# Attention's tail reordered: routing into VectorE's waits, the last product earlier, two banks for the last transpositions

**Profiler page.** How to read it: one execution, slowest core, us unless ns; L and a number is a source line. 1 busy time by engine, 2 the same in 40 slices (tenths; PEclk the granted TensorE clock), 3 DMA queues, 4 the chain that set the end, 5 groups by cost and what they waited for, 6 DMA issues and landing times. The chain is left out here.

```text
span 400.7 us, 7645 instructions; the slowest of 8 cores (397.4 to 400.7 us)
## 1 busy us (share of the span) xinstructions
PE 357.7 (89%) x2656; PEld 214.9 (54%) x2656; DVE 286.4 (71%) x659; ACT 235.2 (59%) x628; POOL 180.2 (45%) x198
## 2 busy tenths in 40 slices
PE   8879798998899999899989988999779788899994
PEld 3253233357667677567767666766636433444432
DVE  1667969875899889999998888943757353666332
ACT  2453222724899999899979966844123463337350
POOL 2094680351493349897998559881031100110000
PEclk9999959998999999999999996999899999999997
DMA  8993300670039003801380000000000006000700
GB/s 196 347 330 95 142 1 2 181 172 2 15 94 242 7 32 114 215 0 31 101 224 5 2 2 1 2 2 2 0 0 2 0 2 160 2 0 2 180 0 21
DMA packets 12875, 29.33 MB, mean 73 GB/s; under 512 B 3460, under 2 KB 9636, under 8 KB 12324
## 3 DMA queue, kind: packets, MB, share of 16 engines
q1 hardware_dynamic: 12836, 28.83, 25.8%
HBM read 23.66 MB, written 5.16 MB: 72 GB/s over the span
## 5 line engine op out<-in xcount | busy, mean ns | idle before, releaser
L1261 ACT ACTIVATE a_e<-a_s,a_nmx 128x384 f32<-128x384 f32 x192 | 110.4, 594 | 19.8 <-DVE a_nmx L1363 18.9
L1363 DVE TENSOR_REDUCE a_nmx<-a_s 128x1 f32<-128x384 f32 x192 | 96.4, 549 | 15.5 <-PE a_s L1085 15.2
L1095 PE MATMUL a_t<-w,a_e 128*128 128x128 f32 x576 | 79.8, 276 | 0.6 <-POOL a_e L1009 0.6
L1095 PEld LDWEIGHTS a_t<-w,a_e 128*128 128x128 f32 x576 | 68.6, 142 | 7.0 <-POOL a_e L1009 1.2
L1009 POOL TENSOR_SCALAR a_e<-a_e,a_ratio 128x384 f32<-128x384 f32 x96 | 54.8, 590 | 37.7 <-DVE a_ratio L1373 37.2
L2009 ACT ACTIVATE k_gl<-k_l 128x768 f32<-128x768 f32 x36 | 27.4, 808 | 24.9 <-PE k_l L1933 24.9
L1261 ACT ACTIVATION_READ_ACCUMULATOR a_e<-a_s,a_nmx 128x1 f32 x192 | 41.6, 217 | 0.0
L1085 PE MATMUL a_s<-a_ke,a_qe 96*128 96x384 bf16 x96 | 27.1, 338 | 6.2 <-ACT a_e L1261 5.3
L1933 PE MATMUL k_l<-k_hTr,w 64*128 64x384 f32 x144 | 28.8, 513 | 2.6 <-ACT k_gl L2009 1.5
L1267 ACT COPY a_dt<-a_t 128x384 f32<-128x384 f32 x48 | 23.4, 488 | 10.9 <-PE a_t L1095 10.6
L1085 PE MATMUL a_s<-n_ke,n_qe 96*128 96x384 bf16 x96 | 25.7, 331 | 4.1 <-SPq L975 2.0
(11 more groups left out here) (391 smaller groups left out, 669.5 us busy)
## 6 DMA issues: line engine op xcount, KB each, us to landing
w<-pack_dram SPq DMA_DIRECT2D x1, 3478.0 KB, 29.2
n_scratch<-n_parts SPq DMA_DIRECT2D x12, 288.0 KB, 2.8
k_wb<-k_gates SPq DMA_DIRECT2D x8, 384.0 KB, 6.3
n_qe<-n_scratch SPq DMA_DIRECT2D x12, 192.0 KB, 3.7
n_ke<-n_scratch SPq DMA_DIRECT2D x12, 192.0 KB, 4.2
a_qe<-n_scratch SPq DMA_DIRECT2D x12, 192.0 KB, 3.6
a_ke<-n_scratch SPq DMA_DIRECT2D x12, 192.0 KB, 4.4
x_r<-x_dram SPq DMA_DIRECT2D x4, 512.0 KB, 9.7
```

Source lines behind the costliest of these rows:

```text
L1095: mm = pe.matmul(t_ps[at % 2][:, 128 * j:128 * j + 128], E[at % RING][:, m, 128 * j:128 * j + 128], W("ident"), start=(m == 0), stop=(m == ...
L1261: act.activation(E[at % RING][:, m, :], s_ps[u % 2][:, m, 0:L], ACT.Exp, bias=nmx[:, u % 4, m:m + 1], accum_out=z[n % 2][:, u, m:m + 1]).t ...
L1363: v.tensor_reduce(nmx[:, u % 4, m:m + 1], s_ps[u % 2][:, m, 0:L], AX_X, ALU.max, negate=True).then_inc(s["mx"], 1)
```

**Old kernel.**

| | before |
|---|---|
| time, median of 3 runs | 403.95 us (403.54 to 405.53) |
| profiled execution | 402.45 us |
| its slowest core, first to last instruction | 400.7 us |
| the 8 cores | 397.4 to 400.7 us |
| TensorE busy | 357.7 us (89%) |
| VectorE busy | 286.4 us (71%) |
| ScalarE busy | 235.2 us (59%) |
| GpSimd busy | 180.2 us (45%) |
| mean granted TensorE clock, slowest core | 0.965 of full speed |

**Task.**

```python
h = tokenizer(x)                    # pooled attention over 4x4 patches: 256 tokens
h = concatenate([h, txt], axis=1)   # 384 tokens
h = h + attn0(layernorm(h))         # differential attention, 8 heads, gated normalization
h = h + ffn0(layernorm(h))          # shared MLP + top two of 4 experts
h = h + attn1(layernorm(h))         # gated linear scan
h = h + ffn1(layernorm(h))          # shared MLP + top two of 8 experts
```

```python
attn = attn[:, :, 0] - lam * attn[:, :, 1]
out = einsum('bhij,bhjd->bhid', attn, v)
out = (out - mu) * rsqrt(var + eps) * ln_gamma + ln_beta
out = out.transpose(0, 2, 1, 3).reshape(b, n, H * 2 * DH)
out = out * sigmoid(x @ Wg + bg)
return out @ Wout + bout
...
gates = softmax(x @ gW + gb)
topv, topi = top_k(gates, 2)
topw = softmax(topv)
```

**Change tried.** TensorE runs the previous image's `ft` between the first expert tasks; the last attention product (`outputs`) stands behind the third expert task rather than behind the filler, the `ot` behind it and the previous image's `op` move up, 12 fillers ahead of the product and 12 at the end are gone, and 32 become 6. The last image's `ft` writes two banks of `t_ps` in place of `misc` twice. ScalarE's order follows. VectorE runs `ranks` and `top_two` between its copies, and adds the previous image's output product behind the gated normalization.

```diff
-                def task(name, c, m):
+                def task(name, c, m, bank=misc):
...
-                            mm = pe.transpose(misc[:, 128 * j:128 * j + 128],
+                            mm = pe.transpose(bank[:, 128 * j:128 * j + 128],
...
                 first_ffn(0)
+                next_task("ft", 0, n - 1)
                 first_ffn(1)
                 transposed_sum(end - 3)
+                next_task("ft", 1, n - 1)
                 outputs(B * G - 2)
                 transposed_sum(end - 2)
                 transposed_sum(end - 1)
                 first_ffn(2)
+                outputs(B * G - 1)
                 first_ffn(3)
-                next_task("ft", 0, n - 1)
-                copied(pe, end - 2)
-                keep_busy(12, 0)
-                outputs(B * G - 1)
-                next_task("ft", 1, n - 1)
+                next_task("ot", 2, n)
                 first_ffn(4)
-                next_task("ot", 2, n)
+                next_task("op", 0, n - 1)
                 first_ffn(5)
                 first_ffn(6)
-                next_task("op", 0, n - 1)
                 first_ffn(7)
-                keep_busy(32)
-                next_task("ft", 0, n)
-                next_task("ft", 1, n)
+                keep_busy(6)
+                task("ft", 0, n, t_ps[0])
+                task("ft", 1, n, t_ps[1])
                 next_task("op", 0, n)
-                keep_busy(12)
...
                 copy(end - 4)
                 first_ffn(0)
+                evac("ft", 0, n - 1)
                 first_ffn(1)
+                evac("ft", 1, n - 1)
+                act.wait_ge(s["r0_dd"], 1)
+                act.activation(r0["gate"]["ee"][:, 0], r0["gate"]["dd"][:, 0], ACT.Exp).then_inc(s["r0_ee"], 1)
                 copy(end - 2)
                 first_ffn(2)
+                output(NT * n + 2)
                 first_ffn(3)
-                evac("ft", 0, n - 1)
-                output(NT * n + 2)
-                evac("ft", 1, n - 1)
                 first_ffn(4)
                 first_ffn(5)
                 first_ffn(6)
                 first_ffn(7)
-                act.wait_ge(s["r0_dd"], 1)
-                act.activation(r0["gate"]["ee"][:, 0], r0["gate"]["dd"][:, 0], ACT.Exp).then_inc(s["r0_ee"], 1)
-                evac("ft", 0, n)
-                evac("ft", 1, n)
+                act.wait_ge(s["op_ps"], n)
+                evac("ft", 0, n, t_ps[0])
+                evac("ft", 1, n, t_ps[1])
...
                 evac("ot", 1, n)
+                ranks(v, s, "r0", 0, r0["gate"], E0, W("tie0"), True, 1)
                 copy(end - 3)
                 heads(n, EARLY)
                 copy(end - 1)
+                top_two(v, s, "r0", 0, r0["gate"], E0, True, 1)
                 evac("ot", 2, n)
                 squares(v, n, k, LATE)
                 heads(n, LATE)
-                evac("op", 0, n - 1)
                 gated_norm(v, n, k, EARLY)
+                v.wait_ge(s["ft_ps"], 2 * n)
                 gated_out(v, n, k, EARLY)
                 gated_norm(v, n, k, LATE)
                 gated_out(v, n, k, LATE)
-                ranks(v, s, "r0", 0, r0["gate"], E0, W("tie0"), True, 1)
-                top_two(v, s, "r0", 0, r0["gate"], E0, True, 1)
+                evac("op", 0, n - 1)
+                v.wait_ge(s["h"], n)
                 evac("op", 0, n)
```

More of the change, by code:

```diff
@@ L1272, in output, with evac @@
                     act.copy(oT[pair % 2][:, :], av_ps[:, 0:256]).then_inc(s["av"], 1)
-                def evac(name, c, m):
+                def evac(name, c, m, bank=misc):
                     k = m % 2
@@ L1295, in evac @@
                         act.wait_ge(s["ft_ps"], 2 * m + c + 1)
-                        act.copy(oF[:, c, :], misc[:, 0:L]).then_inc(s["ft"], 1)
+                        act.copy(oF[:, c, :], bank[:, 0:L]).then_inc(s["ft"], 1)
                 def first_ffn(i):
```

**Estimate beforehand.** The prediction took VectorE's late normalization, then TensorE's filler-padded stream, to bound the tail. Terms 4.5 + 0.9 + 1.75 = 7.1 us, less 1 us for the clock, net about 6.1 us: 397.8 us, range 396.0 to 400.4.

**After the run.** The edit saved 2.4% of the run time.

The changed kernel took 394.88 us (median of 4 runs, 394.21 to 400.97) against 403.88 us for the kernel before beside it: a ratio of 0.976, 95% interval 0.972 to 0.980. In five further runs of the same kernel, beside 15 of before, the median was 396.58 us and the ratio 0.980 (0.977 to 0.982). So the gain is about 2.2%, some 8 to 9 us, and the forecast of 6.1 us was too small. One run of the first four and one of the second five was disturbed on one die; the ratios leave them out.

The account below looks back on a forecast made before the run.

Parts of the forecast that it names:

- two limits: In attention's tail for the last image: VectorE's late start of the gated normalization, then TensorE's stream padded with filler.
- the early attention product: Last attention product ahead of filler and two expert products: VectorE's normalization estimated to start at about 274, not 278.8.
- The last transpositions 4.5 us earlier: On TensorE before the last output product: fewer fillers and less idle time put the transpositions at 279.0, 4.5 us earlier.
- Routing in VectorE's waits: Routing ranks and top two, run into VectorE's waits, should fit there and were not on the path at the end.
- The two banks 0.9 us: Two banks for the last transpositions shorten the way from them to the output product by about 0.9 us.
- The end of the tail 1.75 us shorter without the last filler: Behind the last output product: without the final filler, the next stage starts 1.75 us sooner.
- All three terms: The tail's gains: transpositions 4.5 us, two banks 0.9 us, no end filler 1.75 us; sum 7.1 us.
- The clock in the next stage 1 us: Unpadded TensorE idles some 2 us; the next stage's first products may run at half speed, 1 us taken off.

**Why the prediction was right in direction and too small in size.**

The forecast was 397.8 us, with a range of 396.0 to 400.4 us: 7.1 us less in the tail and 1 us lost again to the clock. In what follows, times within the tail are counted from GpSimd's gate addition, an operation that the change does not move.

**What bounded the tail: two limits, and the forecast named the right ones.** The main cause of the gain is that VectorE no longer waits for the previous image's output product before it normalizes the last image, together with the removal of the filler that had covered this wait on TensorE. It needs both. With the filler taken out alone the kernel took 403.52 us (0.999 of before), and TensorE stood idle for 3.78 us ahead of the last transpositions. With the order and banks alone it took 400.37 us (0.989). With both, 394.88 us (0.976). The last output product started 0.8, 1.5 and 5.8 us earlier in the three. The decisive part of the order is not the early attention product, which the forecast put first: with only the previous image's product and its additions put back in their old places, the last output product came 4.4 us later and the kernel took 402.92 us (0.995). The traces show why. With the filler alone taken out, the last attention product already started at 5.73 us, for 7.04 us before and 5.92 us in the changed kernel, and VectorE had finished its last variance at 9.94 us, for 11.12 and 9.58 us. So moving this product ahead brought VectorE forward by some 0.4 us only. A kernel without this move alone wasn't run.

**The last transpositions 4.5 us earlier, as the forecast had it:** they came 4.69 us earlier. TensorE reached them without idle time, 0.36 us behind VectorE's last operation, so it was the limit, as forecast, and VectorE close behind it.

**Routing in VectorE's waits:** the forecast said that the routing ranks and top two would fit there and were not on the path at the end. They fit: they ended 0.5 us before VectorE was released for the last attention product's result. It was not quite free, as the ranks kept VectorE from one of its copies (3.60 us behind the gate addition for 1.62), and TensorE's twelve transpositions around it took 1.84 us for 1.53; what that cost in the end wasn't run. And they had been on the path: before the change ScalarE's copy of the last image's first transpositions stood behind the routing's exponential, which waited for the ranks.

**The two banks 0.9 us:** the way from the transpositions to the product shrank by 1.11 us. With one bank put back alone the product came 0.76 us later. The other 0.35 us is the copy that no longer stands behind the routing's exponential: it now follows its transpositions by 0.6 us for 0.98 us.

**The end of the tail 1.75 us shorter without the last filler:** the time from the output product's start to the next stage shrank by 2.0 us. The further 0.3 us is the clock: the product had run for 1.87 us, partly at half clock, and now took 1.52 us at full clock. All three terms were slightly undersized, and the tail lost 7.8 us on the core of the forecast for the 7.1 us forecast, and 8.05 us on the mean core, as on two cores the old tail had held more half clock and lasted 28.5 us.

**The clock in the next stage 1 us:** right mechanism, too small. The first stretch of the next stage, up to its first addition to `h`, takes 7.96 us at full clock, and took 8.75 us on the core of the forecast, but 9.87 us on the mean core of two executions, up to 11.47 us. Before the change it was 8.03 us on the mean core: a loss of 1.8 us. With 12 filler transpositions put back behind the last product the clock held, and the stretch took 7.96 us on all 8 cores.

**The step that failed.** The forecast took one core's path through the tail, 7.1 less 1 us, as the change of the time of the slowest of 8 cores, and put all that lies beyond this path at nothing, without a reason. For the tail and the start of the next stage the net came out as forecast, 8.05 less 1.84, or 6.2 us on the mean core. That this fits so well is luck, as the tail was undersized by almost as much as the clock's loss. But the mean core became 7.9 us shorter over 27 runs before and 7 after, and the slowest core 8.8 us, since the slowest stood 3.4 us above the mean before and 2.5 us after. Of the 1.7 us on the mean core beyond the tail, the profiled executions (one of before, two of after) place 0.56 us ahead of the tail and 0.39 us in the stages behind the first addition, where most cores take about 101 us, and single ones 102 to 104 us. The rest, some 0.7 us, is the difference between the profiled executions and all the runs. The same reckoning gives 1.4 us beyond the tail for the kernel with the filler at the end put back, 1.2 us with the previous image's product back, 0.2 us with the order or the fillers alone, and nothing with one bank, from 3 to 9 runs each. Whether the new tail makes falls of the clock elsewhere rarer, or those few executions drew well, the runs don't settle: within one execution of the same kernel the cores reach the tail 6 to 7 us apart, on unchanged instructions. The spread shows in the times too: the first four runs came out at 394.88 us, below the range, and the five later ones at 396.58 us, inside it. A range for the slowest of 8 cores should have been widened toward the fast side by this spread.

**What to carry to other kernels.**

Where one engine waits under filler and another waits for a product that it doesn't need yet, look at both at once: here the filler alone gave 0.1%, which is within the noise, the order with the banks 1.1%, and both together 2.2%. When a wait is shortened in one queue, ask which later operation of the same queue stood behind it only by order. Price filler by what follows: 12 filler transpositions that delay the next stage by 0.4 us were worth 2 us of clock in it, while 38 others could go.

**What the runs showed of the hardware.**

**The shorter tail moved the loss of clock, it didn't end it.** TensorE's granted clock fell behind pauses of 0.94, 0.97 and 0.66 us in a row before the change, in the tail itself, and behind pauses of 0.77 and 2.20 us after it, in the next stage. On cores that ran the same instructions the slow stretch had a different length: over the two profiled executions of the changed kernel the first stretch of the next stage took between 8.48 and 11.47 us. The Trainium skill, "TensorE: Matmul & The Clock Gate", Part 1 (The HAM clock gate), says that the activity gate's ratio is binary: it passes half of the pulses or all of them, never a ratio between. The windows agree, with 0.50 and 1.00, and a value such as the 0.64 at 284 to 286 us holds a change: in steps of half a microsecond it is 1.00 up to 284.5 and 0.50 from 285 us on.

**Filler transpositions held the clock.** With 12 of them put back between the last product and the start of the next stage, the granted clock stayed at 1.00 through 280 to 290 us on the core shown, and the stretch that followed was 7.96 us on all 8; without them it fell to 0.50 at 286 to 288 us. The Trainium skill, "TensorE: Matmul & The Clock Gate", Part 4 (PE-mode transpose), says of one kernel's transpositions that they don't count as busy in the same way and that the full clock doesn't engage for them. In this case, with f32 transpositions of 128x128 from an engine that was already at full clock, the measurement decides: they were enough to keep it there. Before the change, on the same core, the clock even rose from 0.50 to 1.00 within 290 to 291 us, behind 2.77 us in which TensorE had run nothing but such transpositions.

**Leaving a block costs 1.3 us behind its last operation.** The next stage's first product started 1.31 us behind the last filler on TensorE (before), and 1.34 us behind VectorE's last addition (after).
